# Causal softmax attention: the mask of the scores moves from TensorE into VectorE's row maximum

## The diff under test

TensorE no longer adds the mask to the scores by query: `mask_score` is gone, and the score matmul itself signals `scored`. VectorE holds a mask of 128 x 512 in SBUF (`mask_s`): zeros in its first 384 columns and the triangle in its last 128, so that its last N columns fit any tile. In place of `reduce_max` one fused `tensor_tensor_reduce` adds the mask to the bank, multiplies by -1, writes the result back into the same PSUM bank and keeps the row minimum, which is the negative of the maximum. `apart` only increments a semaphore on the engine. The masks of the second product (`mask_keys`) stay on TensorE.

```diff
+        mask_s = sb("mask_wide", [P, S])
...
                 nc.tensor.matmul(s_ps[u % NSB][:, 0:N], qz[:, par, h, qi * P:(qi + 1) * P],
-                                 ks[:, par, 0:N], start=True, stop=False, skip_group_check=True)
-
-            def mask_score(u):
-                qi = UNITS[u][0]
-                nc.tensor.matmul(s_ps[u % NSB][:, qi * P:(qi + 1) * P], identb[:, :], maskb[:, 0, :], start=False, stop=True,
-                                 skip_group_check=True).then_inc(scored, 1)
+                                 ks[:, par, 0:N], start=True, stop=True).then_inc(scored, 1)
...
                         if n == 0:
                             keys(b, g, par, u)
                             mask_keys(u)
-                        mask_score(a)
...
                 if first:
-                    pe.wait_ge(consts, 3)
+                    pe.wait_ge(consts, 4)
...
                 for u in range(NU):
                     score(b, 0, 0, u)
-                    mask_score(u)
...
                     dve.wait_ge(scored, n + 1)
-                    nc.vector.reduce_max(nmax[:, qi, h:h + 1], s_ps[u % NSB][:, 0:(qi + 1) * P], AX, negate=True)\
-                        .then_inc(maxed, 1)
+                    apart(dve, c)
+                    bank = s_ps[u % NSB][:, 0:(qi + 1) * P]
+                    nc.vector.tensor_tensor_reduce(bank, bank, mask_s[:, S - (qi + 1) * P:S], -1.0, 3e38, ALU.add, ALU.min,
+                                                   nmax[:, qi, h:h + 1]).then_inc(maxed, 1)
...
+                nc.vector.memset(mask_s[:, 0:S - P], 0.0)
+                nc.vector.tensor_copy(mask_s[:, S - P:S], maskf[:, 0, :]).then_inc(consts, 1)
```

More of the change, by code:

```diff
@@ L2186, in first @@
                 dve.wait_ge(zeroed, 1)
+                dve.wait_ge(consts, 4)
             def body(b, first, last):
```

## The computation

```python
B, T, C = hidden_states.shape          # 4, 512, 256
H, dh = 32, 8
q = split_heads(hidden_states @ Wq.T + bq)
k = split_heads(hidden_states @ Wk.T + bk)
v = split_heads(hidden_states @ Wv.T + bv)
...                                    # rotary embedding of q and k
scores = jnp.einsum('bhqd,bhkd->bhqk', q, k) / math.sqrt(dh)
causal = jnp.tril(jnp.ones((T, T), dtype=bool))
scores = jnp.where(causal[None, None], scores, -jnp.inf)
weights = jax.nn.softmax(scores, axis=-1)
out = jnp.einsum('bhqk,bhkd->bhqd', weights, v)
out = out.transpose(0, 2, 1, 3).reshape(B, T, H * dh)
return out @ Wo.T + bo
```

## The kernel as it stood

| what | us |
|---|---|
| median of 3 runs (2177.90 to 2182.03) | 2180.64 |
| the profiled execution's own time | 2182.68 |
| its span | 2180.9 |
| PE busy (TensorE, matmuls), share of the span | 1974.9, 91% |
| DVE busy (VectorE) | 1289.0, 59% |
| ACT busy (ScalarE) | 873.6, 40% |
| PE busy between 1300 and 1380 us of the span (80.0 us), inside the groups of one block | 73.7 |
| DVE busy there | 46.3 |

### Its profile

One profiled execution on the slowest core, in us unless ns is written; L12 is line 12 of the kernel. 1 busy time (PEld: TensorE's weight loads), 2 busy tenths in 40 slices (PEclk: granted clock), 3 DMA queues, 4 the chain that ended last, 5 costly groups with the idle time before them and its releaser, 6 DMA issues. The chain is left out here.

```text
span 2180.9 us, 32193 instructions
## 1 busy us (share of the span) xinstructions
PE 1974.9 (91%) x11344; PEld 1457.4 (67%) x11344; DVE 1289.0 (59%) x2598; ACT 873.6 (40%) x1517; POOL 301.8 (14%) x394
## 2 busy tenths in 40 slices
PE   5999999999799999999779889799799899999998
PEld 3666666666477888888545556456465677888887
DVE  4666666666576655565556556466465765555554
ACT  2333333333265433433135445245256554343332
POOL 1222222222000001001211111111210000100100
PEclk9999999999999999999879989889899999999999
DMA  9300000000216231311111011011010134223111
GB/s 343 101 1 1 1 0 0 0 1 0 85 38 157 74 94 51 90 49 44 57 26 34 10 35 34 10 32 28 18 30 23 52 93 125 74 71 94 45 51 52
DMA packets 66232, 115.77 MB, mean 53 GB/s; under 512 B 14264, under 2 KB 30776, under 8 KB 65720
## 3 DMA queue, kind: packets, MB, share of 16 engines
q1 hardware_dynamic: 66104, 114.05, 18.7%
HBM read 83.15 MB, written 24.04 MB: 49 GB/s over the span
## 5 line engine op out<-in xcount | busy, mean ns | idle before, releaser
L2103 DVE TENSOR_REDUCE b_neg_max<-b_ps_scores 128x1 f32<-128x384 f32 (+3 forms) x512 | 235.8, 487 | 178.2 <-PE b_ps_scores L1858 174.7
L2245 ACT ACTIVATE b_exp<-b_ps_by_keys 128x256 f32<-128x256 f32 (+3 forms) x512 | 210.2, 441 | 177.1 <-PE b_ps_by_keys L1896 174.2
L1853 PE MATMUL b_ps_scores<-b_k_stack,b_q_stack_one 128*128 128x384 f32 (+3 forms) x512 | 199.3, 426 | 34.7 <-DMA b_q_stack_one<-b_q_stack 33.8
L1892 PE MATMUL b_ps_by_keys<-b_q_stack_neg,b_k_stack_one 128*128 128x256 f32 (+3 forms) x512 | 176.9, 365 | 14.7 <-ACT b_exp L2245 11.6
L1634 POOL CAST f_low_rank_stack<-f_soft_stack 64x1024 fp32r<-64x1024 f32 x64 | 71.2, 1113 | 806.8 <-PE f_ps_up L1116 668.7
L536 POOL TENSOR_TENSOR a_roped<-a_roped,a_rope_sin 128x512 f32<-128x512 f32 x80 | 123.8, 1547 | 413.7 <-DVE a_rope_sin L435 413.7
L1503 ACT ACTIVATE f_hidden_high<-f_gated 128x512 fp32r<-128x512 f32 (+1 forms) x120 | 75.8, 632 | 245.8 <-PE f_ps_down_low L1141 123.3
L1853 PEld LDWEIGHTS b_ps_scores<-b_k_stack,b_q_stack_one 128*128 128x128 f32 x512 | 110.1, 216 | 75.8 <-issue 36.2
L307 PE MATMUL a_ps_proj<-xT,a_w_qkv 128*128 128x512 f32 x320 | 152.5, 600 | 5.5 <-DVE a_rope_sin L435 5.4
L1503 ACT ACTIVATE f_low_rank_stack<-xT 64x1024 fp32r<-64x1024 f32 x128 | 135.0, 1054 | 54.6 <-DVE xT L1331 53.0
L1297 DVE TENSOR_TENSOR f_hidden_low<-f_gated,f_hidden_high 128x512 fp32r<-128x512 f32 (+1 forms) x120 | 82.7, 689 | 110.6 <-ACT f_hidden_high L1503 110.0
(11 more groups left out here) (251 smaller groups left out, 4727.8 us busy)
## 6 DMA issues: line engine op xcount, KB each, us to landing
f_scalar_rows<-scalars SPq DMA_DIRECT2D x64, 256.0 KB
soft_rows<-f_softT SPq DMA_DIRECT2D x8, 1024.0 KB, 7.1
f_soft_rows<-soft_rows SPq DMA_DIRECT2D x32, 256.0 KB, 3.2
b_k_stack_one<-b_k_stack SPq DMA_DIRECT2D x128, 64.0 KB, 2.0
f_scalar_rows<-scalars SPq DMA_DIRECT2D x64, 96.0 KB, 2.5
b_q_stack_one<-b_q_stack SPq DMA_DIRECT2D x128, 48.0 KB
w_copy<-in_w1p SPq DMA_DIRECT2D x1, 4800.0 KB, 27.1
e_first_layer<-in_w SPq DMA_DIRECT2D x1, 3840.0 KB, 39.1
```

Source lines behind the costliest of these rows:

```text
L1853: nc.tensor.matmul(s_ps[u % NSB][:, 0:N], qz[:, par, h, qi * P:(qi + 1) * P], ks[:, par, 0:N], start=True, stop=False, skip_group_check=True)
L1892: nc.tensor.matmul(bank[:, 0:N], kz[:, par, h, kj * P:(kj + 1) * P], qn[:, par, kj * P:S], start=True, stop=False, skip_group_check=True)
L2103: nc.vector.reduce_max(nmax[:, qi, h:h + 1], s_ps[u % NSB][:, 0:(qi + 1) * P], AX, negate=True)\
L2245: nc.scalar.activation(ex[:, kj % 2, h, 0:S - kj * P], p_ps[u % NPB][:, 0:S - kj * P], ACT.Exp)\
```

## Measured

The kernel now needs 0.69% less time.

The changed kernel takes 2164.71 us (median of 5 runs, 2163.52 to 2168.84), the kernel before 2180.64 us (5 runs, 2177.90 to 2185.38). The ratio is 0.9931, 95% interval 0.9912 to 0.9949: faster by 0.7%.

A forecast was written before the change was run, and what follows sets the result against it. It took TensorE to be near its limit inside a group of four heads, with waits for copied q rows and banks. Terms: -17 us + 2 us, so 2180.6 - 15 = 2166 us, 8 times in 10 within 2150 to 2204 us.

The forecast's parts named there:

- TensorE's issue slots: Softmax stage, scores by query: 512 mask matmuls removed, each holding TensorE's issue for 0.04 us, 20 us in all.
- 12 of 20 us are real: TensorE in the head groups: 12 us reach the end; savings behind the q copy chain's start only lengthen its wait.
- 5 us from shorter waits of TensorE for banks: Softmax groups: maxima start earlier, saving some 5 us of TensorE's 25.0 us of waits for banks VectorE must read.
- a surplus of 2 us: VectorE's row maximum: second operand and write back cost 512 x 6 ns = 3 us, entered in the sum as 2 us.
- The strongest way to the other side: VectorE's fused instruction: some 150 ns above the maximum adds 77 us and lengthens bank waits, about 2200 us; slower 0.32.

## Afterwards

### Why the time came out as it did

**The main cause.** TensorE is the bound from the first score of a group to the transposes that stack the next q, and this part held twelve of the sixteen mask matmuls. Leaving them out shortened it from 7.39 to 6.65 us at full clock. The rest of the group did not change, 6.58 us before and after: it is the time from the stack over ScalarE's copy and the DMA transfers of four heads' rows to the next score, with the same 1.32, 0.62 and 4.64 us between these steps in both kernels. A kernel that kept the masks of the last four scores, all in that rest, measured 2166.1 us with ratio 0.9924, the same as the change (0.9931); with nine filler matmuls put into the first part that part rose from 6.65 to 7.05 us and the ratio to 0.9948.

**Step by step.**

- The prediction said that TensorE's issue slots carry the gain: right. Its size of a slot, 0.04 us from one start distance, was too small. That distance is only from the mask's start to the next matmul. With a plain maximum on VectorE and no masks the first part was 6.56 us, so twelve masks had cost 0.83 us. Nine of them stood behind another bf16 mask and cost 0.055 us each. Three stood between two f32 score matmuls and cost 0.07 to 0.13 us, as the second score and the key matmul behind it no longer followed each other as closely (0.20 us for 0.12 us).
- It said that 12 of 20 us are real, since what is saved behind the stack is lost in the wait for the copied q rows: the place was right, as three quarters of the masks stood in the first part and the second kept its length. The size was not. With the masks out and the plain maximum the kernel gained 24 us (ratio 0.9889), where the prediction has 12 us for the slots and 5 us for the banks. Nor did the saved time go into the wait for the q rows, which was 48.1 us before and 45.1 us after; the wait for the split maximum on the same stretch grew from 11.5 to 16.6 us. With the masks out and the plain maximum these two waits are 50.9 us and 11.9 us, so there the saved time did go into the wait for the q rows.
- It took 5 us from shorter waits of TensorE for banks, as the maxima start earlier: this failed, and those waits were misread. Of the 25.0 us, 24 are 29 idle times like this one, of the weight loads alone:

```profile
1307.42 0.19 PEld L1853 LDWEIGHTS b_ps_scores<-b_k_stack,b_q_stack_one 128*128 128x128 f32 x1 [0.84 <-DVE b_neg_max L2103]
```

There TensorE was busy with the matmuls by v (from 1306.43 on without a gap), so next to nothing was to be won. The sum was 27.1 us in the changed kernel, 23.2 us in the kernel before with each mask put right behind its score, which signals the score earlier and was 0.7% slower, and 36.1 us with the masks out and the plain maximum, the fastest of all: it says nothing of the time.
- It gave the fused instruction a surplus of 2 us, from a plain two-operand add (689 ns) against the maximum (683 ns) at 128x512. That was too little. The pass takes 716 ns, and a second instruction of 142 ns reads the result out. Back to back the two overlap: at 128x512 the passes start 0.65 us apart (1305.96, 1306.60, and the next instruction at 1307.25), plain maxima 0.60 us (three from 1309.02 to 1310.83). A bank comes free later too: at 256 columns 0.49 us behind the start of the pass, for 0.43 us. The price in the windows is 0.09 us in each of 24 first parts, 0.4 us in the last group of each of 4 blocks and about 0.7 us at the start of each block, 2.2 + 1.6 + 2.7 = 6.5 us. By the ratios, 0.9931 with the fused instruction and 0.9889 with the plain maximum in the same order of matmuls, it is 9 us; their intervals just overlap.
- The strongest way to the other side was a surplus of 150 ns for each maximum, which would have made it slower. The second instruction of 142 ns is real, but hides for the most part behind the next pass. Where TensorE still had twelve masks, the fused instruction made the first part 7.60 instead of 7.39 us, and that kernel was 0.7% slower than before: without the slots freed, the fused instruction alone is a loss.

The predicted 2166 us lies 1 us from the measured 2164.7 us, and that closeness is luck: the prediction added -17 us for the masks and the banks and +2 us for the fused instruction, the runs give -24 us and +9 us. Both sums are -15 us.

**What the clock took.** Were all of it at full clock, the sum would be 24 x 0.74 us in the first parts, 4 x 0.65 us towards the end of each block (12.93 to 12.28 us from the split maximum of its seventh group to that of its eighth), 4 x 0.1 us at the blocks' starts, together 21 us; the profiled spans differ by 14.3 us. The granted clock of TensorE, 0.962 over the span before, is 0.951 after. In the changed kernel four groups behind the first of a block ran their first part at 0.65 or 0.66, that is partly at the lower of the two levels (1.2 and 2.4 GHz), before the change one. Windows of the changed kernel over the second part of a group at full clock and the first part of the next:

```profile
1331.03:1337.66 6.63, 5.53 (x50) 3.51 (x48) 4.49 (x15) 3.30 (x10) 0.00 (x0) 1.00 0.12 30
1337.66:1347.50 9.84, 9.83 (x50) 6.24 (x51) 5.36 (x24) 4.74 (x9) 2.19 (x7) 0.65 0.11 27
```

A first part takes 9.84 us here instead of 6.65 or 6.9 us, about 3 us more; three such groups more make 9 us, which closes the account to within about 3 us. What is left has two signs: the stretches between the blocks, outside this account, were 4 to 5 us shorter, and the softmax stage began 2.1 us later. The clock fell behind a stretch in which PE was busy 5.53 of 6.63 us, as in the groups that kept the full clock. The kernel with the last four masks kept had one such group in its profile, like the kernel before, and a span of 2157.3 us, 23.6 us less. By single profiles it is not shown that the change makes these falls likelier: the profile of the kernel with twelve masks kept had six, that with the mask right behind its score none, that with the plain maximum two. Over all runs, though, the mean granted clock was 0.951 to 0.956 in the five of the changed kernel and 0.953 to 0.963, 0.959 on average, in 17 of the kernel before timed for the experiments. It was 0.951 to 0.957 with the masks out and the plain maximum, 0.946 to 0.956 with the fused instruction and twelve masks kept, and 0.957 to 0.962 with the fillers. A difference of 0.005 of 2165 us is of the size of the time given back; what causes it is open.

### What to carry to other kernels

Cut a pipelined period at the point where a fixed latency chain starts, and count what is removed on either side: work taken out beside a copy and transfer chain of 6.58 us gave nothing, while twelve matmuls ahead of it gave 0.74 us. Price a small matmul by the distance from its predecessor to the second matmul behind it, with and without it (0.055 to 0.13 us here), and not from the distance to its successor alone (0.04 us), since its neighbours' starts move too. Before counting on a wait of the weight loads, look whether the matmuls stood still at that time: here 24 us of such waits cost next to nothing. When a pass with a reduced result replaces a plain reduction, look for its second instruction and ask when the buffer comes free, not only how long the pass is.

### What was unexpected of the hardware

The fused VectorE pass with a row result is two instructions, 716 ns at 128x512 and 142 ns. The Trainium skill, page VectorE: DVE Perf Modes, section Two Vector instructions with no wait between them, counts an operation that also writes out its accumulator as two, the main one and an accumulator read; this case's trace agrees, with 126 reads beside 126 passes between 1260 and 1380 us.

A bf16 matmul in front of an f32 one costs more than its own slot. At full clock an f32 matmul with 384 columns lets the next start 0.18 us after its own start when it stands behind another f32 one, and 0.26 us when it stands behind a bf16 mask; with 256 columns it is 0.12 and 0.21 us. So the same matmuls took 0.46 us more per group when each mask stood between two f32 matmuls instead of beside the other bf16 mask (7.85 for 7.39 us), and the changed distances between starts add up to 0.47 us. The weight load of an f32 matmul behind an f32 one started 0.10 us after that one's start; with a bf16 mask between them it started at 0.17 us. That the loads are the reason for the longer distances is read from the rows and was not tested by itself.
